# One exponential per two key blocks, and the feed-forward stage in one block, in a fused attention layer

## The edit

Two things change. First, the exponential is taken once for two key blocks, over 2048 columns, after the scores of the odd block; it is emitted ahead of the product with V of the block before. Second, the token mix stays behind head pair 3, while the matmul groups R, K and V, which stood behind head pairs 3, 4 and 5, now stand together behind head pair 4.

```diff
-        def emit_ffn1R(bnd):
-            tk_sg = bnd["sg"] = [None] * NCH
+        def emit_ffn1(bnd):
+            tk_sg = [None] * NCH
+            tk_ka = [None] * NCH
...
-        def emit_ffn1K(bnd):
-            tk_ka = bnd["ka"] = [None] * NCH
-            pu = cy["ffn_pu"]
...
-        def emit_ffn1V(bnd):
-            tk_sg = bnd["sg"]
-            tk_ka = bnd["ka"]
-            pu = cy["ffn_pu"]
...
+                    if c % 2 == 1:
+                        if c >= 4:
+                            wslot = tk_pvg.get((pr, c - 3))
+                        elif pr >= 1:
+                            wslot = tk_pvg.get((pr - 1, 12 + c))
+                        else:
+                            wslot = cy["pvg"].get(12 + c)
+                        po = ((c // 2) % 2) * 2048
+                        tk_exp[(pr, c)] = tk_exp[(pr, c - 1)] = Sc(
+                            lambda s, po=po: s.activation(
+                                PT[:, po:po + 2048], psc[:, 0:2048],
+                                AF.Exp, scale=0.125),
+                            waits=[tk_qk, wslot], inc=1)
                     if c >= 1:
                         emit_pv(pr, c - 1)
-                    if c >= 4:
-                        wslot = tk_pvg.get((pr, c - 4))
-                    elif pr >= 1:
-                        wslot = tk_pvg.get((pr - 1, 12 + c))
-                    else:
-                        wslot = cy["pvg"].get(12 + c)
-                    po = (c % 4) * 1024
-                    tk_exp[(pr, c)] = Sc(
-                        lambda s, reg=reg, po=po: s.activation(
-                            PT[:, po:po + 1024], psc[:, reg:reg + 1024],
-                            AF.Exp, scale=0.125),
-                        waits=[tk_qk, wslot], inc=1)
...
                     elif pr == 3:
                         emit_bndD(pend_b)
-                        emit_ffn1R(pend_b)
                     elif pr == 4:
-                        emit_ffn1K(pend_b)
-                    elif pr == 5:
-                        emit_ffn1V(pend_b)
+                        emit_ffn1(pend_b)
...
```

## What the kernel has to compute

```python
x = x + _layernorm(_L0_attn_ref(_layernorm(x), z_q, b_q, z_k, b_k, w_v, b_v))
x = x + _layernorm(_L0_ffn_ref(_layernorm(x), W_r, W_k, W_v, mu_r, mu_k))

def _L0_attn_ref(x, ...):
    Q = poincare_fully_connected(x, z_q, b_q, C)
    K = poincare_fully_connected(x, z_k, b_k, C)
    V = x @ w_v.T + b_v
    ...
    scores = jnp.einsum('bhqd,bhkd->bhqk', Qh, Kh) / np.sqrt(D_K)
    probs = jax.nn.softmax(scores, axis=-1)
    out = jnp.einsum('bhqk,bhkd->bhqd', probs, Vh)

def _L0_ffn_ref(x, ...):
    xr = mu_r * x + (1.0 - mu_r) * x_prev      # x_prev: the token before
    xk = mu_k * x + (1.0 - mu_k) * x_prev
    r = sigmoid(einsum('btc,dc->btd', xr, W_r))
    k = einsum('btc,dc->btd', xk, W_k)
    out = r * einsum('btc,dc->btd', square(relu(k)), W_v)
```

## Baseline

| what | value |
|---|---|
| time, median of 2 runs | 3566.09 us (3566.05 to 3566.12) |
| the profiled execution's own time | 3600.64 us |
| its span on the slowest core | 3599.1 us (fastest core 3555.7) |
| PE busy | 1902.1 us (53%) |
| ACT busy | 1687.1 us (47%) |
| DVE busy | 1454.5 us (40%) |
| share of ACT in the chain that ended last | 31% |
| share of PE in it | 26% |
| share of DVE in it | 23% |
| first products with V of two successive head pairs | start at 1407.45 and 1430.90 us |
| one of the four casts after a head pair | 0.70 us |
| longest single wait of the matmuls of line 895 on DVE | 104.0 us |
| granted clock, 156 to 172 us, PE busy throughout | 0.81 |
| granted clock, 180 to 192 us, PE idle throughout | 0.50 |

### Profiler output for the unedited kernel

The page is one execution under the profiler, slowest core; times in us unless marked ns, Lnnn a source line. Parts: engine busy times, 40 slices in busy tenths (PEclk is TensorE's granted clock), DMA queues, the critical chain, the costliest instruction groups (busy, mean ns, idle before and its releaser), DMA issues.

```text
span 3599.1 us, 27893 instructions; the slowest of 8 cores (3555.7 to 3599.1 us)
## 1 busy us (share of the span) xinstructions
PE 1902.1 (53%) x7360; PEld 584.9 (16%) x7360; DVE 1454.5 (40%) x2455; ACT 1687.1 (47%) x1721; POOL 162.1 (5%) x256
## 2 busy tenths in 40 slices
PE   0464352267578588483315453424774875875604
PEld 0121120011122122120101221101111211211102
DVE  2344544111624624624524545440134263363363
ACT  0233645367555556453102544554774575564501
POOL 0001011100000000000000010010000000000000
PEclk9965676689877777797657776757887987988957
DMA  5412111622303313211152121017232231241111
GB/s 84 94 47 47 35 36 35 110 76 65 89 14 88 87 27 87 75 28 47 24 106 72 45 59 39 14 41 135 65 76 52 52 97 40 52 124 27 37 47 36
DMA packets 325787, 217.11 MB, mean 60 GB/s; under 512 B 276224, under 2 KB 284544, under 8 KB 325632
## 3 DMA queue, kind: packets, MB, share of 16 engines
q1 hardware_dynamic: 287488, 109.87, 13.8%
q0 software_dynamic: 38144, 105.45, 11.9%
HBM read 169.03 MB, written 42.21 MB: 59 GB/s over the span
## 4 chain that ended last, share of the span: by engine, by line
ACT 31%; PE 26%; DVE 23%; DMA 9%; issue 7%; SPq 2%; DVEq 1%; ACTq 1%; POOL 0%; POOLq 0%
ACT pool L1101 18%; PE p_attA L1045 3%; PE psc L646 3%; PE psc L945 3%; PE psc L681 3%; PE psc L1076 3%; DVE pool L861 3%; DMA pool<-s_vaug 3%; PE psc L920 2%; DMA pool<-x 2%; PE p_attB L1053 2%; DVE dump L371 2%; DVE dump L368 2%; ACT pool L508 2%; ACT pool L537 2%
## 5 line engine op out<-in xcount | busy, mean ns | idle before, releaser
L1101 ACT ACTIVATE pool<-psc 128x1024 bf16<-128x1024 f32 x1024 | 1049.8, 1025 | 579.6 <-PE psc L1083 507.7
L1045 PE MATMUL p_attA<-pool 128*65 128x512 bf16 x1024 | 435.1, 425 | 380.3 <-ACT pool L1101 226.0
L1106 DVE CAST pool<-p_attA 1x512 bf16<-1x512 f32 x64 | 43.8, 684 | 1076.3 <-PE p_attB L1053 1055.4
L1076 PE MATMUL psc<-pool 64*128 64x512 bf16 x1024 | 426.0, 426 | 93.9 <-DMA pool<-s_vaug 93.9
L1053 PE MATMUL p_attB<-pool 128*65 128x512 bf16 x1024 | 435.6, 425 | 0.0
L1083 PE MATMUL psc<-pool 64*128 64x512 bf16 x1024 | 426.3, 427 | 0.0
L895 PE MATMUL psc<-pool,w_sb 128*128 128x512 bf16 x512 | 134.4, 421 | 379.0 <-DVE smc L884 371.9
L461 PE MATMUL psc<-dump,ones_bf 128*128 128x512 bf16 x64 | 35.7, 585 | 434.1 <-DVE dump L455 434.1
L681 PE MATMUL psc<-w_sb,pool 128*128 128x512 bf16 x512 | 156.5, 475 | 173.1 <-DVE pool L696 172.6
L1045 PEld LDWEIGHTS p_attA<-pool 128*65 128x65 bf16 x1024 | 115.0, 112 | 713.1 <-issue 713.1
L1076 PEld LDWEIGHTS psc<-pool 64*128 64x128 bf16 x1024 | 91.3, 94 | 565.4 <-issue 565.4
(11 more groups left out here) (128 smaller groups left out, 2408.7 us busy)
## 6 DMA issues: line engine op xcount, KB each, us to landing
pool<-s_vaug SPq DMA_DIRECT2D x64, 520.0 KB, 4.6
pool<-s_kfm SPq DMA_DIRECT2D x64, 512.0 KB, 3.4
pool<-x POOLq DMA_DIRECT2D x8, 2048.0 KB, 8.5
pool<-x POOLq DMA_DIRECT2D x32, 512.0 KB, 3.8
out<-pool POOLq DMA_DIRECT2D x32, 512.0 KB, 3.0
s_vaug<-pool POOLq DMA_DIRECT2D x32, 260.0 KB, 2.4
s_qfm<-pool POOLq DMA_DIRECT2D x32, 256.0 KB, 4.2
s_kfm<-pool POOLq DMA_DIRECT2D x32, 256.0 KB, 4.4
```

The source lines that it names most:

```text
L1045: T(lambda t, c=c, po=po, vof=vof: t.matmul(p_attA[0:65, :], vsl[:, vof:vof + 65], PT[:, po:po + 512], start=(c == 0), stop=(c == 15), ski ...
L1076: T(lambda t, kof=kof, qof=qof, reg=reg: t.matmul(psc[:, reg:reg + 512], Ksl[0:64, kof:kof + 128], Qsl[0:64, qof:qof + QB], start=True, st ...
L1101: lambda s, reg=reg, po=po: s.activation(PT[:, po:po + 1024], psc[:, reg:reg + 1024], AF.Exp, scale=0.125),
```

## Timing with the edit

New time over old: 1.2839, so slower.

The changed kernel takes 4583.48 us (median of 11 runs, 4578.2 to 4624.09) against 3566.09 us (median of 10 runs, 3563.55 to 3637.99). The ratio is 1.2839, with a 95% interval of 1.2787 to 1.2891: 1017 us slower. In part of the runs of the kernel before, the profiled one among them, the cores of one die show a lower granted clock (0.773 instead of 0.788 in the median of the die) and the time lies near 3600 us instead of 3566, so differences in microseconds are taken from 3566. In the profiled run of the changed kernel the spans of the eight cores lie between 4573.8 and 4600.1 us, and their mean granted clocks between 0.628 and 0.637; before, the mean of the profiled core was 0.771.

What follows compares the result with a forecast made beforehand. The prediction took lost overlap of ACT and PE in attention, with PE mostly at low clock, to bound the kernel: 3566 + 1077 (head pairs) - 165 (hidden mix wait) = 4478 us, lowered to 4450, range 4130 to 4650.

Steps and rivals of the forecast that it cites:

- PE's next work would stand behind the exponential's end: Attention: the wide exponential reads both halves of the score banks, so the next scores wait for its end; overlap gone.
- its low clock: PE in attention: idling about 2 us in every round, it was expected to stay mostly at the low clock.
- rounds of 4.4 us: Attention at high clock: 1.88 us exponential, two PE blocks of 1.12 us, about 0.3 us hand-offs; about 4150 us in all.
- The price of the wide exponential: ACT: 2048 columns cost 1025 + 2 x 427 = 1.88 us, saving only about 0.26 us per two blocks.
- The hidden wait for the token mix: DVE idle before the R matmuls, 371.9 us: sequence ends keep about 104 us each, about 165 us hidden behind head pair 4.
- K and V behind R: Feed-forward matmul groups: putting K and V behind R moves the same matmuls and costs little.
- +1077 us: Attention: about 40.3 us per head pair, 16.8 us more than before, over 64 head pairs.
- the base: Attention of the kernel before: a head pair was taken to last 23.45 us.
- The slow round of 5.3 us: Attention at low clock: a key block costs PE 1.51 us after idling; five of seven rounds were taken as slow.
- The turn to the next head pair: End of each head pair: the last two products with V, 1.8 us, plus the casts, 3.2 us.
- casts already covered: Whole kernel: the sum of 4478 us was rounded down to 4450 for casts covered by other waits.
- The rival: Attention: overlap as before saves 133 us, hidden mix wait all 372 us; about 3060 us; chance of over 2% faster 0.02.

## Review

### Why the prediction was right

**Main cause.** The wide exponential takes away the overlap of ACT and PE, and this costs more than the whole loss: with the wide exponential alone, and the feed-forward matmuls at their old places, the kernel took 4765.8 us, 1200 us more than the 3566.1 before. One exponential now reads both halves of the score banks, so the next scores can't be written before its end, it can't start before both score blocks are there, and the products with V of both blocks need its result. Two exponentials of 1024 columns, issued in exactly that order and with those waits, took 4695.8 us; the same instructions in the order of the kernel before, with everything else alike, took 3438.9 us. Order and waits alone cost 1257 us. The prediction named this step, that PE's next work would stand behind the exponential's end, and the profile shows it as ACT idle 3.41 us of every 5.29 us from one exponential to the next (a round), with PE idle 2.2 us of it while ACT works.

The prediction gave the score banks as the reason that PE stops. In the trace PE's wait ends at a product with V instead: 994.4 us before these products, and none for ACT before the scores, which stand behind a product in PE's order. Both would be released by the end of the same exponential, and no run here separates them. A wide exponential with the products of the two blocks before it left to run beside it was not tried; it would show how much of the overlap comes back.

The Trainium skill, page "Perfetto Trace Analysis", section "Matmuls" under "Optimizing Tensor Performance", says that independent matmul groups should rotate through different banks so that the reading of one overlaps the matmuls of the next. The pair of kernels with 4695.8 and 3438.9 us agrees in direction.

**The clock.** The prediction took PE to stay mostly at its low clock, 1.2 GHz, since it would idle about 2 us per round. This was right: matmuls in the rounds start 0.43 us apart, and the granted clock was 0.54 over 37 us of a head pair. With four unused matmuls in each idle stretch the granted clock was 0.97, the round fell from 5.29 to 3.96 us and the kernel from 4583.5 to 4057.6 us. So at least 526 us of the loss are the clock's (the unused matmuls did not hold it high throughout), and they are paid only because the lost overlap leaves PE idle. A round without the low clock still has both engines' work in a row, which is why 619 us remain against the kernel with the regrouping alone. The same page of the Trainium skill, section "Matmul Optimizations", says that the matmul engine scales its power with utilization and that matmuls should run back to back in batches; the run with the unused matmuls agrees in direction. For a high clock throughout, the prediction gave rounds of 4.4 us and about 4150 us; the run with the unused matmuls, mostly at the high clock, was lower, because the 1.12 us per key block behind those figures were read at a granted clock of 0.81, and a block took 0.87 us at 1.00.

**The price of the wide exponential.** It was put at 1.88 us from the step between 512 and 1024 columns; it measured 1.877 us. Replacing two narrow ones in the same order saved 112 us, against the 133 us that the prediction used for the case without a slowdown; the kernel with the narrow pair ran at a slightly higher mean clock (0.643 against 0.630), which makes the saving look smaller.

**The hidden wait for the token mix.** The prediction expected that about 165 us of the wait would be hidden by moving the matmuls R, K and V together behind the next head pair: the idle time before the R matmuls fell from 371.9 to 207.4 us, 164.5 us. In time the move brought 182 us beside the wide exponential (4765.8 to 4583.5 us) and 127 us beside the narrow one (3566.1 to 3438.9 us, where 134 us of the wait went). That K and V behind R would cost little fits: the gains are about as large as the waits that went.

**What was mis-sized.** The sum came to 4478 us, 105 us below the measured time, and was then lowered to 4450; the range up to 4650 held it. The term that was too small is that of the wide exponential, put at 16.8 us for each of 64 head pairs, +1077 us. With the wide exponential alone the kernel took 1200 us more, 18.7 us per head pair. The regrouping, 182 instead of 165 us, takes back 17 of the 123 us that were missing.

Most of the gap per head pair lies in the base: 23.45 us was the length of one head pair that starts with several blocks at the low clock, while in a stretch without feed-forward work eight took about 22.5 us each. The new head pair was put at 40.3 us; the one in the timeline takes 41.0. This is close, but by errors against each other. A head pair has eight exponentials, so seven rounds. They took 37.3 us where 35.3 were put: two of the seven were taken as fast, and all were at about 5.3 us or more. (The slow round of 5.3 us was itself rounded up: its terms, 1.88 + 2 x 1.51 + 0.3, give 5.2, and it measured 5.29.) The turn to the next head pair took 3.7 us where 5.0 were put. Its terms were the last two products (1.8 us) and the four casts in full (3.2 us); they left out the eighth exponential (1.88 us), and the casts partly run beside the first exponential of the next head pair, which starts at 1412.79 us, when the casts have just begun (1412.33 us). The last step, to lower the sum for casts already covered, had no row behind it and went the wrong way. That the forecast lies within 3% of the measured time is thus in part luck.

**The rival.** The strongest way to another result was that the wide exponential would overlap as before and save its fixed cost, for about 3060 us. The fixed cost was saved, 112 us, and it is about an eleventh of what the lost order costs.

### What to carry to other kernels

Before joining two instructions that each empty one half of a double buffer, ask what the other engine does meanwhile: here 112 us of fixed cost were saved and 1257 us of overlap and clock were lost. Add to the lost overlap what the new gaps do to the matmul clock, by reading a stretch of the same kernel just behind such a gap. And a wait right behind a long step of another engine is cheap to hide: moving the matmuls one head pair further took the kernel from 3566.1 to 3438.9 us, 3.6%, by itself.

### What the hardware showed that was not expected

- More matmuls made the kernel faster: 2048 unused ones of 128 x 512 moved the mean granted clock of the profiled core from 0.630 to 0.859 and took 526 us off.
- In dense matmul stretches of the kernel before (152 to 172 us, PE busy throughout), the granted clock is 0.81; in the kernel with the unused matmuls it is 0.97 over 360 us and 1.00 between 825 and 844 us, with PE idle 1.21 us in every round. What sets it between these values was not tested.
- The clock can rise while PE stands idle. In the changed kernel it was 0.50 over the 30 us from 1375 to 1405 us, rose to 1.00 between 1409 and 1411 us, while PE did nothing, stayed there until 1416 us, with PE busy 1.10 of the last 4 us, and was at 0.54 in the 37 us after. So the two last products with V and the next two score blocks, from 1411.07 us on, ran at the high clock. One head pair earlier it was the same (1.00 from 1370 to 1375 us). What brings the rise about is not shown by any run here. Windows of PE (window, PE busy, granted clock, DMA share, GB/s):

```profile
1408.00:1409.00 1.00, 0.89 (x3) 0.50 0.00 0
1409.00:1410.00 1.00, 0.00 (x0) 0.90 0.13 12
1410.00:1411.00 1.00, 0.00 (x0) 1.00 0.76 176
1411.00:1412.00 1.00, 0.93 (x4) 1.00 0.97 386
...
1415.00:1416.00 1.00, 0.47 (x2) 1.00 0.62 106
1416.00:1417.00 1.00, 1.00 (x4) 0.51 0.00 0
```

- One exponential that reads four score banks shows no extra price: 1877 ns for 2048 columns and 1025 for 1024, so 852 ns for the second 1024 columns, about twice the 427 ns from 512 to 1024 (that of 512 columns writes f32, the others bf16).
